# Score banks by slot size, new orders on all engines in the attention stages, and the rounded rows loaded tile by tile

**Trace summary.** How to read it: one execution, slowest core, us unless ns; L and a number is a source line. 1 busy time by engine, 2 the same in 40 slices (tenths; PEclk the granted TensorE clock), 3 DMA queues, 4 the chain that set the end, 5 groups by cost and what they waited for, 6 DMA issues and landing times.

```text
span 2088.1 us, 36010 instructions; the slowest of 8 cores (2074.4 to 2088.1 us)
## 1 busy us (share of the span) xinstructions
PE 1865.0 (89%) x11992; PEld 1048.8 (50%) x11992; DVE 1366.1 (65%) x2238; ACT 1082.0 (52%) x1630; POOL 373.3 (18%) x528
## 2 busy tenths in 40 slices
PE   0321999999999999999889999999999999999997
PEld 0321656666657575757444444444455544444443
DVE  3891855555555556565767998878877595647461
ACT  4996436766666676767565666654378700000000
POOL 0001000111011111111003222222111154334240
PEclk9855999999999999999989999999999999999999
DMA  9999666777776777776537778776599678657451
GB/s 306 314 325 347 201 242 242 260 255 259 259 264 247 253 273 259 267 253 214 186 107 250 267 273 285 256 260 219 193 320 302 219 245 255 239 165 265 166 177 40
DMA packets 84981, 507.93 MB, mean 243 GB/s; under 512 B 11968, under 2 KB 12224, under 8 KB 33984
## 3 DMA queue, kind: packets, MB, share of 16 engines
q1 hardware_dynamic: 35712, 252.89, 35.6%
q0 software_dynamic: 44480, 235.96, 32.3%
q10 hardware_dynamic: 4608, 16.78, 2.7%
HBM read 463.63 MB, written 41.94 MB: 242 GB/s over the span
## 4 chain that ended last, share of the span: by engine, by line
PE 79%; DMA 8%; DVE 4%; ACT 4%; issue 4%; DVEq 0%; SPq 0%; ACTq 0%; POOL 0%; POOLq 0%
PE bk L1520 21%; PE bk L1425 18%; PE ac L1345 9%; PE ac L1330 9%; PE ac L1338 5%; DMA ws<-wa 5%; PE bk L1496 4%; PE op L1403 3%; PE tp L1390 3%; PE sp L1362 2%; PE ac L1425 2%; PE bt L1470 1%; DVE mx L781 1%; ACT ws L1068 1%; DMA xf<-xf_d 1%
## 5 line engine op out<-in xcount | busy, mean ns | idle before, releaser
L1520 PE MATMUL bk<-w2q,hqT 128*128 128x512 fp8e4 x2048 | 443.5, 379 | 0.0
L1425 PE MATMUL bk<-wr,xf 128*128 128x512 fp8e4 x1792 | 390.0, 380 | 0.0
L1520 PEld LDWEIGHTS bk<-w2q,hqT 128*128 128x128 bf16 x2048 | 200.0, 98 | 239.5
L1068 ACT ACTIVATE ss<-ss 128x2048 f32<-128x2048 f32 x144 | 275.0, 1911 | 18.4 <-DMA ss<-wa 10.5
L1147 ACT ACTIVATE pr<-sp,nb,qs 128x2048 bf16<-128x2048 f32 (+7 forms) x128 | 168.3, 1315 | 221.7 <-DVE nb L784 220.3
L1425 PEld LDWEIGHTS bk<-wr,xf 128*128 128x128 bf16 x1792 | 175.5, 98 | 210.2 <-issue 2.1
L1330 PE MATMUL ac<-xqT,wq 128*128 128x512 bf16 x1024 | 232.1, 382 | 2.3 <-DVE wq L617 2.1
L1345 PE MATMUL ac<-wq,xqT 128*128 128x256 bf16 x2048 | 231.4, 273 | 1.1 <-ACT vv L1137 0.9
L781 DVE TENSOR_REDUCE mx<-sp 128x1 f32<-128x2048 f32 (+7 forms) x128 | 173.6, 1356 | 70.4 <-PE sp L1363 69.9
L1345 PEld LDWEIGHTS ac<-wq,xqT 128*128 128x128 bf16 x2048 | 198.4, 98 | 24.3 <-issue 1.6
L613 DVE TENSOR_SCALAR wi<-ws,wsc 128x1024 int32<-128x1024 f32 x176 | 160.5, 912 | 71.1 <-PE bk L1520 41.3
(11 more groups left out here) (156 smaller groups left out, 2370.2 us busy)
## 6 DMA issues: line engine op xcount, KB each, us to landing
ws<-w SPq DMA_DIRECT2D x128, 1024.0 KB, 6.5
ss<-w POOLq DMA_DIRECT2D x110, 1024.0 KB, 7.4
ws<-wa SPq DMA_DIRECT2D x74, 1024.0 KB, 8.9
ss<-wa SPq DMA_DIRECT2D x19, 1024.0 KB, 13.0
sz<-w POOLq DMA_DIRECT2D x18, 1024.0 KB, 7.4
ss<-wp POOLq DMA_DIRECT2D x16, 1024.0 KB, 7.2
h_d<-hr POOLq DMA_DIRECT2D x128, 128.0 KB, 5.1
ws<-wp SPq DMA_DIRECT2D x16, 1024.0 KB, 8.9
```

Of the source, the lines that this page charges most:

```text
L1068: a.activation(buf[:, :], buf[:, :], AF.Abs, accum_out=cs[:, n:n + 1]).then_inc(a_sum.sem, a_sum.up(n))
L1425: m = te.matmul(acc[:, :], xf[t][:, cc * P:(cc + 1) * P], wr[f % 2][:, cc * 512:(cc + 1) * 512], start=(cc == 0), stop=(cc == CC - 1))
L1520: m = te.matmul(bk[t][:, :], hqT[q][t][:, (fc % 16) * P:(fc % 16 + 1) * P], w2q[n % 8][:, e * 512:(e + 1) * 512], start=(fc == 0), stop=(f ...
```

**Old kernel.**

- median of 3 runs: 2089.95 us (2088.76 to 2260.33)
- profiled execution, its own time: 2089.64 us
- profiled execution, span of the slowest core: 2088.1 us (all cores 2074.4 to 2088.1)
- busy: PE, DVE, ACT, POOL: 1865.0, 1366.1, 1082.0, 373.3 us
- chain that ended last: PE, DMA, DVE, ACT, issue: 79%, 8%, 4%, 4%, 4%
- mean granted clock of each core: 0.962 to 0.969

**Reference program.**

```
x = L0_attn_x                                   # 4 x 2048 x 2048, f32
xn = _layernorm(x)
x + attn(xn) + ffn(xn)

attn: qkv  = bitlinear(xn, w_qkv)               # activations rounded to 8 bits, weights to -1, 0, 1
      attn = softmax(causal(q k^T * D**-0.5))   # 16 heads of 128
      out  = bitlinear(attn v, w_proj)
ffn:  h = gelu(bitlinear_ln(xn, w1, b1))        # 2048 -> 8192
      out  = bitlinear_ln(h, w2, b2)            # 8192 -> 2048
_weight_quant: w scaled by mean |w| of the whole matrix, then rounded and clipped to -1, 0, 1
_act_quant:    each row scaled by 127 / max |row|, then rounded
```

**Modification.**

- The slots of a group come in a new order, and the scores of a slot begin at column `SB[i]`: small slots lie in the banks that others leave free. `scores` waits for the exponential of the last slot that shares a bank with it (`sprev`).
- The loops over slots on TensorE, VectorE and ScalarE become written lists: where scores, transposes, products, copies, row maxima, reciprocals, rounding of weights and filler units stand is new in all groups, and unit (7, 19) moves into group 7.
- `scores` of a group's first head waits for that head's keys and queries only.
- Each `xf[t]` is loaded once the projection units that read its place are done, from unit (7, 12) on; `b1s` lies elsewhere and is loaded after (7, 11). Weights of the first layer are rounded after (7, 3), (7, 5) and (7, 18).
- The first 16 `z` have places of their own. In group 7 six of them are taken through Gelu and Square (before: 14), and five through the running extremes; the rest follow in the stage after it, the extremes two per unit until they have caught up.

```diff
-ORDER = (7, 0, 6, 1, 5, 2, 4, 3)
+ORDER = (7, 2, 4, 3, 6, 1, 5, 0)
...
+SB = (1536, 1536, 1024, 0, 0, 0, 0, 0)
+
+
+def sbanks(sg):
+    i = slot_of(sg)[2]
+    return set(range(SB[i] // 512, (SB[i] + nblk(i) * P - 1) // 512 + 1))
+
+
+def sprev(sg):
+    return max([x for x in range(max(0, sg - 6), sg) if sbanks(x) & sbanks(sg)], default=-1)
...
-def fillers(s):
-    return range(20 * s // 16, 20 * (s + 1) // 16)
+EARLY = 16
+GELUS = 6
+EXTREMES = 5
+
+
+def runs(u):
+
+    def upto(v):
+        return min(v - 1, EXTREMES + (v - EARLY + 1) + (v - EARLY + 1) // 1) if v >= EARLY else EXTREMES
+
+    return range(upto(u - 1), upto(u))
...
-def early(s):
-
-    return range(16 * (s - 2) // 14, 16 * (s - 1) // 14) if s >= 2 else range(0)
-
-
-def early_gelu(s):
-
-    return range(early(s).start // 2 * 2 - 2, early(s).start // 2 * 2) if (
-        s >= 3 and early(s).start // 2 > early(s - 1).start // 2) else range(0)
...
-    b1s = [at(f"b1s{i}", 512, F32, 148 + 2 * i) for i in range(2)]
+    b1s = [at(f"b1s{i}", 512, F32, 140 + 2 * i) for i in range(2)]
     zz = [at(f"zz{i}", 512, F32, 176 + 2 * i) for i in range(8)]
+    zz += [at(f"zz{i + 8}", 512, F32, (68, 70, 92, 94, 64, 66, 80, 82)[i]) for i in range(8)]
+
+    def zb(u):
+        return zz[u if u < 16 else u % 8]
+
+    def zprev(u):
+        return -1 if u < 16 else u - 16 if u < 24 else u - 8
...
-            for n in range(NA, NA + 7):
+            for n in range(NA, NA + 5):
                 load_piece(n)
-            s.wait_ge(p_u.sem, p_u.at((7, 19)))
             for t in range(NT):
+                if t == 4:
+                    load_piece(NA + 5)
+                s.wait_ge(p_u.sem, p_u.at((7, 12 + t // 2)))
                 s.wait_ge(st_xf.sem(t), st_xf.full(t))
                 s.dma_start(out=xf[t][:, :], in_=xf_d[t, :, :]).then_inc(ld_xf.sem(t), 16)
-            for n in range(NA + 7, NA + 88):
+            for n in range(NA + 6, NA + 88):
...
-            g.wait_ge(p_u.sem, p_u.at((7, 19)))
+            g.wait_ge(p_u.sem, p_u.at((7, 11)))
             load_b1(0)
             load_b1(1)
             store_o(6)
+            b1_at = {8 * f + 1 - {1: 8, 2: 6, 3: 3}.get(f, 0): f + 1 for f in range(1, 15)}
             for u in range(16 * NT):
                 f, t = divmod(u, NT)
-                if t == 1 and 1 <= f < 15:
-                    load_b1(f + 1)
-                if u == early_gelu(15).stop:
+                if u in b1_at:
+                    load_b1(b1_at[u])
+                if u == GELUS:
...
-                        v.wait_ge(p_u.sem, p_u.at((7, LASTUNIT[n - NA])))
+                        v.wait_ge(p_u.sem, p_u.at((7, (3, 3, 5, 5)[n - NA])))
                     elif h == 0 and f < 2:
-                        v.wait_ge(p_u.sem, p_u.at((7, 19)))
+                        v.wait_ge(p_u.sem, p_u.at((7, 18)))
                     elif h == 0:
...
-                v.tensor_reduce(mx[:, sg % 2:sg % 2 + 1], sp_[:, 0:nblk(i) * P], op=ALU.max, axis=AX,
+                v.tensor_reduce(mx[:, sg % 2:sg % 2 + 1], sp_[:, SB[i]:SB[i] + nblk(i) * P], op=ALU.max, axis=AX,
...
-                if u >= 8:
-                    v.wait_ge(a_sq.sem, a_sq.at(u - 8))
-                else:
+                if zprev(u) >= 0:
+                    v.wait_ge(a_sq.sem, a_sq.at(zprev(u)))
+                elif u < 8:
                     v.wait_ge(a_sum.sem, a_sum.at(NA + NS1 - 1))
-                v.scalar_tensor_tensor(zz[u % 8][:, :], (ac[u % 2] if u < 16 else bk[(u - 16) % 6])[:, :], dq1[:, t:t + 1], b1s[f % 2][:, :],
+                else:
+                    v.wait_ge(p_o.sem, p_o.at(111))
+                v.scalar_tensor_tensor(zb(u)[:, :], (ac[u % 2] if u < EARLY else bk[(u - EARLY) % 6])[:, :], dq1[:, t:t + 1], b1s[f % 2][:, :],
...
+            e = 112
+            pT_copy(e - 2, 1)
+            row_max(e)
+            pT_copy(e - 1, 0)
+            inverse(e - 1)
+            z_evac(0)
+            row_max(e + 1)
+            pT_copy(e, 0)
+            inverse(e)
+            tern_half(NA + 4, 0)
+            z_evac(1)
+            pT_copy(e, 1)
+            row_max(e + 2)
+            pT_copy(e + 1, 0)
+            inverse(e + 1)
+            tern_half(NA + 4, 1)
+            tern_half(NA + 5, 0)
+            z_evac(2)
+            run_ext(0)
+            inverse(e + 2)
+            row_max(e + 3)
+            pT_copy(e + 2, 0)
+            z_evac(3)
+            pT_copy(e + 2, 1)
+            row_max(e + 4)
+            pT_copy(e + 3, 0)
+            inverse(e + 3)
+            z_evac(4)
+            tern_half(NA + 5, 1)
+            pT_copy(e + 4, 0)
+            row_max(e + 5)
+            inverse(e + 4)
+            tern_half(NA + 6, 0)
+            z_evac(5)
+            pT_copy(e + 4, 1)
+            inverse(e + 5)
+            row_max(e + 6)
...
+            z_evac(14)
+            run_ext(1)
+            run_ext(2)
+            pT_copy(e + 12, 0)
+            row_max(e + 13)
+            tern_half(NA + 11, 0)
+            inverse(e + 12)
+            z_evac(15)
+            pT_copy(e + 12, 1)
+            row_max(e + 14)
+            inverse(e + 13)
+            tern_half(NA + 11, 1)
+            pT_copy(e + 13, 0)
+            run_ext(3)
+            run_ext(4)
+            row_max(e + 15)
+            pT_copy(e + 14, 0)
+            inverse(e + 14)
+            pT_copy(NSLOT - 2, 1)
+            pT_copy(NSLOT - 1, 0)
+            inverse(NSLOT - 1)
...
-            for u in range(early_gelu(13).stop, 14):
-                run_ext(u)
-            for u in range(16, 16 * NT):
+            for u in range(EARLY, 16 * NT):
...
-                run_ext(u - 2)
+                for r in runs(u):
+                    run_ext(r)
...
-                a.activation(pr[sg % 2][:, 0:nblk(i) * P], sp_[:, 0:nblk(i) * P], AF.Exp,
+                a.activation(pr[sg % 2][:, 0:nblk(i) * P], sp_[:, SB[i]:SB[i] + nblk(i) * P], AF.Exp,
...
+            out_evac(e - 2)
+            exponent(e)
+            qv_evac(7, 19)
+            out_evac(e - 1)
+            exponent(e + 1)
+            gelu_sq(0)
+            exponent(e + 2)
+            out_evac(e)
+            exponent(e + 3)
+            out_evac(e + 1)
+            exponent(e + 4)
+            out_evac(e + 2)
+            gelu_sq(1)
+            exponent(e + 5)
+            out_evac(e + 3)
+            out_evac(e + 4)
+            exponent(e + 6)
+            gelu_sq(2)
+            exponent(e + 7)
+            out_evac(e + 5)
+            exponent(e + 8)
+            out_evac(e + 6)
+            exponent(e + 9)
+            out_evac(e + 7)
+            exponent(e + 10)
+            out_evac(e + 8)
+            gelu_sq(3)
+            gelu_sq(4)
+            out_evac(e + 9)
+            exponent(e + 11)
+            exponent(e + 12)
+            out_evac(e + 10)
+            out_evac(e + 11)
+            gelu_sq(5)
+            exponent(e + 13)
+            exponent(e + 14)
+            out_evac(e + 12)
+            out_evac(e + 13)
+            exponent(e + 15)
+            out_evac(NSLOT - 2)
+            out_evac(NSLOT - 1)
...
-            for u in range(early_gelu(15).stop, 16 * NT):
+            for u in range(GELUS, 16 * NT):
...
-                if sg % 16 == 0:
-                    te.wait_ge(v_k.sem, v_k.at((gr, 9)))
-                    te.wait_ge(a_qv.sem, a_qv.at((gr, 11)))
-                if sg >= 1:
-                    te.wait_ge(a_exp.sem, a_exp.at(sg - 1))
+                if sg % 8 == 0:
+                    te.wait_ge(v_k.sem, v_k.at((gr, 9 if hd else 3)))
+                    te.wait_ge(a_qv.sem, a_qv.at((gr, 11 if hd else 5)))
+                if sprev(sg) >= 0:
+                    te.wait_ge(a_exp.sem, a_exp.at(sprev(sg)))
                 kt, qt = kT[2 * (gr % 2) + hd], qT[2 * (gr % 2) + hd]
                 n = nblk(i) * P
                 for lo in range(0, n, 512):
                     hi = min(n, lo + 512)
-                    te.matmul(sp_[:, lo:hi], qt[:, i * P:(i + 1) * P], kt[:, lo:hi], start=True, stop=(hi < n))
-                te.matmul(sp_[:, n - 256:n], idb[:, :], msk[:, :], start=False, stop=True).then_inc(
+                    te.matmul(sp_[:, SB[i] + lo:SB[i] + hi], qt[:, i * P:(i + 1) * P], kt[:, lo:hi], start=True, stop=(hi < n))
+                te.matmul(sp_[:, SB[i] + n - 256:SB[i] + n], idb[:, :], msk[:, :], start=False, stop=True).then_inc(
...
-            for sg in range(NSLOT + 2):
-                g, s = divmod(sg, 16)
-                if 1 <= sg < NSLOT:
-                    scores(sg)
-                if 1 <= sg <= NSLOT:
-                    probs_t(sg - 1, 0)
-                if sg >= 2:
-                    attn_v(sg - 2)
-                if g < 7:
-                    for j in fillers(s):
-                        unit(g + 1, j)
-                elif sg < NSLOT:
-                    for u in early(s):
-                        ffn_unit(u)
-                if 1 <= sg <= NSLOT and nblk(slot_of(sg - 1)[2]) > 8:
-                    probs_t(sg - 1, 1)
...
```

(297 more changed lines are left out.)

220 lines of the change are left out of this document (169 added, 51 removed).

**Effect.** The kernel now needs 1.9% less time.

| | before | after |
|---|---|---|
| median | 2090.48 us (4 runs) | 2051.84 us (4 runs) |
| ratio, 95% interval | | 0.9813 [0.9802, 0.9825] |
| span of the profiled core | 2088.1 us (core 5) | 2049.1 us (core 7) |
| busy: PE, DVE, ACT | 1865.0, 1366.1, 1082.0 us | 1853.4, 1360.9, 1084.9 us |
| chain: PE, DMA, DVE, ACT, issue | 79, 8, 4, 4, 4% | 81, 8, 4, 3, 3% |

The kernel is 38.6 us faster by the medians. Some executions ran in a slower state of the chip (one of the four of the kernel before took 2260.33 us), and every ratio here is of the others alone.

The account below looks back on a forecast made before the run. TensorE was taken to bound the kernel, so only its idle time and clock loss could be gained. Sum: 2090 - 9 (regular groups) - 25 (group 7) + 2 (stage after) = 2058 us, range 2042 to 2082.

Parts of the forecast that it names:

- First term: Six regular attention groups: free banks and new orders take away about 1.5 us in each, 9 us in all.
- free banks and new orders: Regular attention groups: these shorten the scores' wait for the exponential and the transposes' for the copy, about 1.5 us each group.
- only 2.75 us can go: Regular attention group: TensorE is busy 96.65 of 99.40 us at full clock, so no more than 2.75 us can be gained.
- Second term: Group 7, the last attention group: from 120.3 to some 95 us, a gain of 25 us.
- The excess over a group's plain work: Group 7: slots with 16 filler units would be 82.8 us; it takes 120.3 us, 37.5 us more.
- The load started earlier: Group 7: the 14.27 us load ahead of the first feed-forward unit starts some seven units earlier; no separate gain given.
- Less early work of the feed-forward layer between the exponentials: Group 7: the change halves the Gelus and with them the table loads between exponentials; no separate gain given.
- Third term: Stage after group 7: put-off extremes updates on VectorE, Gelus and Squares on ScalarE cost 2 us only.
- The way to a slower kernel: Each group: ready operations behind late ones, VectorE starving TensorE; 2 us lost in seven groups, 10 behind, about 2105 us.

**Why the prediction held, and where two of its terms were wrong.**

The forecast was 2058 us in a range of 2042 to 2082, and 2051.84 us was measured. The kernel became faster, as forecast, by less than 2%. The sum came out near because two mis-sized terms cancelled in part: the attention groups ahead of the last brought 13 us more than counted, the last group 10 us less. That part is luck.

**The main cause.** 22 of the 38.6 us came from the seven groups in which TensorE does attention between projection units, and there from where the written lists put things, in a regular group above all the filler units. With the old loops put back in those groups alone, and banks, slot order and the last group left as changed, a group went from 96.25 to 100.21 us and the kernel lost 29 us of its gain. That is more than 22; that the old loops suit the new slot order less than the old one would explain it, but was not tried. Moving nothing but the four double fillers in the kernel before, to stand behind the two largest slots of each head, took a group from 99.57 to 97.60 us, 2.0 of the 3.3 us, and the kernel down by 13 us. The mechanism is seen in one place of each trace. TensorE behind the scores of the largest slot, kernel before, core 5 (start, us, what, idle before it in brackets):

```profile
585.88 3.62 PE L1330 MATMUL ac<-xqT,wq 128*128 128x512 bf16 x16
590.27 0.27 PE L1362 MATMUL sp<-kT,qT 128*128 128x256 bf16 x1 [0.78 <-ACT pr L1147]
```

The kernel after:

```profile
571.84 7.07 PE L1670 MATMUL ac<-xqT,wq 128*128 128x512 bf16 x32
578.75 0.61 PE L1737 MATMUL tp<-idb,pr 128*128 128x128 bf16 x8
```

From the end of the large scores, at 585.0 us, their row maximum and exponential took 5.2 us: longer than one filler unit of 3.5 us, shorter than two. The next scores need that exponential, so one unit left TensorE waiting 0.78 us and two left it no wait. The old loop spread its double units evenly, and they stood in slots of 4 and 8 key blocks, not in those of 16 and 14.

**First term: 1.5 us from each of six regular groups, 9 us in all.** It was 3.3 us in each of the five regular groups and 22 us over all seven. Three steps failed.

The prediction had the right wait, that of the scores for the exponential, but named free banks and new orders as what takes it away. With all scores back at column 0 a group took 96.39 us against 96.25, so the free banks brought next to nothing; the places of the double filler units brought most.

It said that only 2.75 us can go, the idle time of TensorE in a group, and counted on 1.5 of them. In the mean of the eight cores the idle time fell from 2.76 to 0.61 us. Busy time itself fell too, from 96.82 to 95.64 us (96.93 to 95.65 in the group shown of core 5), with the same work, so busy time was no floor. A part of the reason can be read off the rows above: a unit of 16 matmuls with a wait behind it shows 3.62 us, two units in one stream 7.07, so by an estimate each break of the stream adds up to 0.17 us to what looks busy. The Trainium skill says in "Perfetto Trace Analysis", section "Identifying the Most-Contended Engine", that matmul busy share is no good measure of how far TensorE is from its limit. This case's traces agree, with 3.3 us removed where 2.75 looked idle.

And the first group was left out of the count. It gained most, 101.1 to 96.0 us. On core 5 before, VectorE had placed a copy that TensorE needed behind the rounding of weights that had not yet come (kernel before):

```profile
287.52 0.75 DVE L613 TENSOR_SCALAR wqn<-ws,wsc 128x1024 int16<-128x1024 f32 x1 [3.09 <-DMA ws<-wa]
...
291.16 0.75 DVE L613 TENSOR_SCALAR wqn<-ws,wsc 128x1024 int16<-128x1024 f32 x1 [1.15 <-DMA ws<-wa]
...
293.58 0.69 DVE L850 COPY pT<-tp 128x1024 bf16<-128x1024 bf16 x1
```

TensorE waited for that copy:

```profile
294.42 0.61 PE L1390 MATMUL tp<-idb,pr 128*128 128x128 bf16 x8 [2.64 <-DVE pT L850]
```

In the changed kernel's first group 0.3 us of such waits are left on this core, although VectorE still waits 3.3 us for weights. In the four kernels of this case with the written lists in the first group it took 96.0 to 96.2 us, in the four with the old loops 100.4 to 104.4.

**Second term: 25 us in group 7, from 120.3 to some 95 us.** It was 14.8 us. The excess over a group's plain work was counted too high, at 37.5 us, because the stretch chosen began at 974 us, before the last two projection units, which the trace has as one row of 7.15 us from 974.42 us on. Counted from the end of those units, the stretch was 112.5 us on core 5 against the 82.8 us that the prediction had worked out for the plain work, some 30 us, and the change took half of it. On core 5 the idle time of TensorE fell by 9.2 us, from 21.3 to 12.1, and its busy time by 6.8 us, from 91.2 to 84.4, of which some 1.4 us was work moved ahead of the stretch; the mean granted clock rose from 0.94 to 0.98. The steps about what would bring it:

- The load started earlier was given a leading part. In the kernel before with the early loads and one unit in each slot, group 7 took 109.4 instead of 110.5 us: almost nothing. The load took 14.27 us, but TensorE waited only 3.0 us for it, and of these 2.1 went; the waits for the exponential and the copy, 17.5 us together, came to 18.7.
- Less early work of the feed-forward layer between the exponentials was right in kind: with 14 Gelus and Squares (for 6) and 14 updates of the extremes (for 5) back in the changed kernel, group 7 took 102.2 instead of 95.7 us. By the ratio of the whole kernel that is 4 us, with intervals that overlap, and how it divides between ScalarE and VectorE was not tried. The prediction had the table loads halved with the Gelus; on core 5 they fell only from 13 to 10 in this stretch, since the six Gelus stand in five places, each with a load to the Gelu and one back.
- The slot order, which the prediction did not price, was worth as much: with the old order in the changed kernel group 7 took 102.4 us. All scores at column 0 cost 2.5 us there, within the 2.9 us by which this stretch differed between the kernel before and the one with nothing but the double fillers moved, whose code for group 7 is the same, and 0.14 us in a regular group.

These three sum to 15.7 us against the 14.8 of the whole, but they were each undone alone, so that they need not add. What the new places of the units in group 7 bring by themselves was not tried, so the cause of this half of the gain is only known in part.

**Third term: 2 us given back by what was put off.** No loss can be laid to it. VectorE is busy 108.10 of 120 us in the stage behind, against 108.01, and TensorE 120.00 of 120 in both. From unit 16 to the end core 5 took 993.9 against 994.0 us, but the mean of the eight cores rose from 992.3 to 994.0. That rise of 1.7 us is near the forecast 2, and yet the changed kernel with 14 Gelus and 14 updates back, which puts nothing off, took 995.5, and the kernel before with the double fillers moved took 993.6, with the early loads 993.3. So the mean differs by more than a microsecond for other reasons, and whether anything was given back stays open.

**The way to a slower kernel** was that fixed lists put a ready operation behind a late one. Here the lists cured that in the first group instead of causing it, and TensorE's waits for the exponential fell from 18.0 to 3.1 us from 200 to 1120 us.

**What to carry to other kernels.**

Where work of fixed size fills the gaps of a chain whose length varies, look first at which links the double portions stand behind, and try them behind the longest; here that alone brought 2.0 us of a group's 99.57. Do not take the busy time of a pipelined TensorE for a floor: compare periods of the same work. A load of 14.27 us that starts late need not cost 14.27 us: TensorE waited 3.0 us for this one, and with the load started early the stretch lost 1.1 us of 110.5. So price such a stretch by its waits, all of them, and begin it behind work that will stay.

**What was not expected of the hardware.**

After long waits in group 7 the granted clock fell to its lower level, 1.2 GHz, for a few microseconds. Kernel before, core 5, TensorE, the scores' wait and the work behind it (start, us, what):

```profile
982.49 0.61 PE L1390 MATMUL tp<-idb,pr 128*128 128x128 bf16 x8
...
987.88 0.27 PE L1362 MATMUL sp<-kT,qT 128*128 128x256 bf16 x1 [4.22 <-ACT pr L1147]
...
988.21 1.01 PE L1390 MATMUL tp<-idb,pr 128*128 128x128 bf16 x8
```

TensorE stood idle for 4.22 us at a granted clock of 1.00, worked on, and the clock went to 0.50 at 988.2 us and back to 1.00 at 991.6. Eight transposes took 1.01 us behind the wait against 0.61 ahead of it. So such waits cost more than their length. On core 5 the mean granted clock of the stretch was 0.94 before, 0.98 after, 0.95 with the Gelus back and 0.94 with the old slot order. A load of ScalarE's table, for the Gelu and again for the exponential, took 1.28 us each way; the Trainium skill gives the same for two functions of different sets ("ScalarE activation tables: per-element evaluation and per-set limits", section "What a function is on this engine"), and the trace agrees.
